# Step sizes of a state-space layer in two row groups, spread by both row halves of the array; the masks moved behind the first exponent

## The chip, the cores and the metric

The kernel runs on the 8 cores of one Trainium2 chip. Each core computes 8 of the 64 images and shares nothing with the others; the time is that of the slowest core, in microseconds on the device. Each core has TensorE (matrix products, which land in the 8 PSUM banks), VectorE, ScalarE, GpSimd (POOL) and SyncE (SP, which issues the transfers here). The time before is 194.44 us, the median of three runs (194.22 to 194.57).

## The reference

A tower of four layers on 5 tokens per image and 256 channels: a tokenizer, a state space with a mixture of experts, two attentions with feed-forwards, and a last attention with a last feed-forward, with a norm behind each part. The change lies in the state space alone:

```
u, res = split(x @ W_in);  u = silu(conv3(u))              # 512 channels d
dt, Bm, Cm = split(u @ W_x)                                 # 16, 16 and 16 columns
delta = softplus(dt @ W_dt + b_dt);  A = -exp(A_log)        # delta: step sizes, per token and channel
deltaA  = exp(delta[b,l,d] * A[d,n])                        # n: 16 states
deltaBu = delta[b,l,d] * u[b,l,d] * Bm[b,l,n]
h = deltaA[t] * h + deltaBu[t];  y[t] = sum_n h * Cm[t]     # one step after the other, t = 0 to 4
y = (y + u * D) * silu(res);  out = y @ W_out
```

## The kernel before

Each engine has its own program, written out by hand in the order in which it works; the engines wait on each other by counted signals. Fillers (`keep_warm`, L367: products of zeros, 512 columns wide, whose results nobody reads) are written into TensorE's program where it would wait.

In the state space the 40 tokens of a core (8 images of 5 steps, N) lie on rows, or columns, next to 512 channels. `dt @ W_dt` (L506) puts 40 rows of 512 channels into bank 0; ScalarE takes the absolute value, exp and log of it (L1544 to L1548), VectorE the largest value of a row (`reach`, L908 by L1077) and the softplus (L1087 to L1094), which gives `delta`, 40 rows of 512. `du` is `delta` times u turned to rows (L508, L1099). `padded_d` holds both, on 128 rows of which 88 are zero.

The recurrence runs on 128 rows, one for each pair of state and image (16 by 8), with 512 channels as columns. To bring a step t there, TensorE multiplies `padded_d` with a matrix `at_step` of zeros and ones (L524, `to_states`): for `delta` this is a spread, for `du` an inflow, nine of them in all, each into a bank of its own. VectorE then forms the exponent's argument (L1107), ScalarE the exp (L1552), VectorE two operations for the new state (L1114, L1117), and TensorE reads the step out, four products of 8 columns (L529). B and C are spread to the 128 rows by two products (L514) and cut to the own image by masks (`b_own`, `c_own`, `b_at`, L1081 to L1084); `b_at` scales h_0 on ScalarE (L1557) and the inflows. When y is whole (L1130, L1132), TensorE multiplies with W_out (L561), the residual gives z (L1135), a norm follows (L392, L913 to L917, with six fillers of the next stage behind it), and the experts begin with L406.

```
dve.wait_ge(*S.given("bc_spread"))                                            # L1080
tt(b_own, BANK[2][:, 0:N], sm("own8"), ALU.mult).then_inc(*did())
...
pe.matmul(BANK[bank], at_step[:, t], x, start=True, stop=True).then_inc(S[signal], 1)   # L524
```

Of the kernel before, what the change touches and what calls it, by code (L numbers as in the profile page):

```python
# [10 lines left out]
ALU = mybir.AluOpType  # L11
# [6 lines left out]
P = 128  # L18
# [20 lines left out]
DI = 512  # L39
DIT = DI // P  # L40
NS = 16
RANK = 16
# [26 lines left out]
def columns(parts):  # L69

    out, at = {}, 0
    for name, kt, width in parts:
# [35 lines left out]
                    "mod gk gs gv gproj",  # L108
    "pe_state_space": "u_in res_in xdt bc w_dt u_turned bc_spread reach_sum spread_1 inflow_0 spread_2 inflow_1 spread_3 inflow_2 y_0 spread_4 inflow_3 y_1 inflow_4 y_2 y_3 y_4 w_out",
    "pe_experts": "gate moe",  # L110
# [7 lines left out]
                     "gagg A_bound",  # L118
    "dve_state_space": "u_read u_conv xdt_copied reach c_own b_at delta du arg_1 arg_2 h_1 arg_3 h_2 arg_4 h_3 h_4 gated_0 gated_1",
    "dve_experts": "gate_shift moe_acc",  # L120
# [14 lines left out]
    "act_last_ffn": "f1_silu*2 fx_0_0 fx_0_1 fx_1_0 fx_1_1 out_rstd",  # L135
    "pool": "filler h_zero xdt_one steps_zero d_zero pr1_far s2_zero o2_zero keep",
}
# [48 lines left out]
def tower(nc, small, packed, steps, first, w_tok, w_mam, w_exp, w_l1, w_l2, w_f3, w_l3, w_f1, w_fh, w_fs, out):  # L186
    ctx = ExitStack()
    with ctx:
        def sb(name, cols, dt=F32):
            return ctx.enter_context(nc.sbuf_tensor(name, [P, cols], dt))  # L190
# [92 lines left out]
        kept = s_(DI)  # L283
        padded_d = sb("padded_d", 2 * DI)
        delta_p, du_p = (view(padded_d, i * DI, DI) for i in range(2))
        dt_a, dt_e, dt_l, dt_w, dt_s, delta, du = (x[0:N] for x in (hs[3], hs[4], hs[2], decay[3], decay[4], delta_p, du_p))
        s2_ = Scratch(WF3, N_F3)
        u_raw, u, sres, skip, tap1, tap2 = (s2_(DIT, N) for _ in range(6))
        s2_(7 * DIT * N)
        posA = s2_(DI)  # L290
        b_own, c_own, b_at = s2_(N), s2_(N), s2_(L)
        bc, reach, bound = s2_(N, rows=slice(0, BC)), s2_(1, rows=slice(0, N)), s2_(1)
        xdt1 = sb("xdt1", N)
        STEPS = sb("steps", (L + 1) * P)
        at_step = STEPS[:, :].rearrange("p (l x) -> p l x", l=L + 1)


# [65 lines left out]
        def _(pe):  # L363
# [126 lines left out]
            def state_space():  # L490
# [14 lines left out]
                pe.wait_ge(*S.given("xdt_copied"))  # L505
                pe.matmul(BANK[0][0:N, :], xdt1[:, :], w["W_dt"][:, 0], start=True, stop=True).then_inc(S["w_dt"], 1)  # L506
                for m in range(DIT):
                    ins = pe.matmul(BANK[5][0:N, m * P:(m + 1) * P], u[:, m], ident, start=True, stop=True)  # L508
                ins.then_inc(S["u_turned"], 1)
                keep_warm(3, 6)  # L510
                pe.wait_ge(*S.given("bc_copied"))
                for i in range(2):
                    r = slice(C_ROW * i, C_ROW * i + NS)
                    ins = pe.matmul(BANK[2 + 2 * i][:, 0:N], SM[r, SMALL["spread8"][0]:SMALL["spread8"][0] + P], bc[r],  # L514
                                    start=True, stop=True)
                ins.then_inc(S["bc_spread"], 1)

                pe.wait_ge(*S.given("steps_in", 16))
                pe.wait_ge(*S.given("reach"))
                pe.matmul(BANK[3][:, 0:1], at_step[0:N, L], reach, start=True, stop=True).then_inc(S["reach_sum"], 1)  # L520
# [16 lines left out]
                to_states(0, du_p, 0, "inflow_0")  # L537
                to_states(7, delta_p, 2, "spread_2")
                to_states(5, du_p, 1, "inflow_1")
                pe.wait_ge(*S.given("arg_1"))  # L540
                to_states(6, delta_p, 3, "spread_3")
                pe.wait_ge(*S.given("h_0"))
                to_states(0, du_p, 2, "inflow_2")
                pe.wait_ge(*S.given("sres"))
                pe.wait_ge(*S.given("c_own"))
                read_out(0)
                pe.wait_ge(*S.given("arg_2"))
                to_states(7, delta_p, 4, "spread_4")
                pe.wait_ge(*S.given("h_1"))
                to_states(5, du_p, 3, "inflow_3")  # L550
                read_out(1)
                pe.wait_ge(*S.given("h_2"))
                to_states(0, du_p, 4, "inflow_4")
                read_out(2)
                read_out(3)
# [347 lines left out]
        def _(dve):  # L903
# [148 lines left out]
            def state_space():  # L1052
# [21 lines left out]
                dve.wait_ge(*S.given("xdt_one"))  # L1074
                copy(xdt1[0:RANK], BANK[2][0:RANK, 0:N]).then_inc(*did("xdt_copied"))
# [4 lines left out]
                dve.wait_ge(*S.given("bc_spread"))  # L1080
                tt(b_own, BANK[2][:, 0:N], sm("own8"), ALU.mult).then_inc(*did())  # L1081
                tt(c_own, BANK[4][:, 0:N], sm("own8"), ALU.mult).then_inc(*did("c_own"))
                dve.wait_ge(*did.latest())
                reduce(b_at, b_own.rearrange("p (b l) -> p l b", l=L), ALU.add).then_inc(*did("b_at"))  # L1084
# [3 lines left out]
                stt(dt_s, BANK[0][0:N, :], 0.0, dt_e, ALU.max, ALU.add).then_inc(*did())  # L1088
                dve.wait_ge(*did.latest())
# [8 lines left out]
                dve.wait_ge(*did.latest())  # L1098
                tt(du, delta, BANK[5][0:N, :], ALU.mult).then_inc(*did("du"))  # L1099
                ts(bound, bound, A_MOST, None, ALU.mult).then_inc(*did())  # L1100
# [3 lines left out]
                def exponent(t):  # L1104

                    dve.wait_ge(*S.given(f"spread_{t}"))
                    stt(decay[t], posA, bound, BANK[(None, 6, 7, 6, 7)[t]], ALU.min, ALU.mult).then_inc(*did(f"arg_{t}"))  # L1107

                def step(t):
                    dve.wait_ge(*S.given(f"decay_{t}"))  # L1110
                    if t == 1:
                        dve.wait_ge(*S.given("h_0"))
                    dve.wait_ge(*did.latest())
                    tt(kept, decay[t], hs[t - 1], ALU.mult).then_inc(*did())  # L1114
                    dve.wait_ge(*did.latest())
                    dve.wait_ge(*S.given(f"inflow_{t}"))
                    stt(hs[t], BANK[(0, 5, 0, 5, 0)[t]], b_at[:, t:t + 1], kept, ALU.mult, ALU.add).then_inc(*did(f"h_{t}"))  # L1117

                exponent(1)
                exponent(2)  # L1120
                step(1)
# [346 lines left out]
        def _(act):  # L1468
# [66 lines left out]
            def state_space():  # L1535
                act.wait_ge(*S.given("u_conv"))
                act_fn(u, u_raw, ACT.Silu).then_inc(*did("u"))
                act.wait_ge(*S.given("res_in"))
# [4 lines left out]
                act.wait_ge(*S.given("w_dt"))  # L1543
                act_fn(dt_a, BANK[0][0:N, :], ACT.Abs).then_inc(*did("dt_abs"))  # L1544
# [3 lines left out]
                act_fn(dt_l, dt_e, ACT.Ln, bias=sm("one", rows=N)).then_inc(*did("dt_log"))  # L1548

# [6 lines left out]
                act.wait_ge(*S.given("b_at"))  # L1556
                act_fn(hs[0], BANK[0], ACT.Copy, scale=b_at[:, 0:1]).then_inc(*did("h_0"))  # L1557
                for t in range(2, L):
# [132 lines left out]
        def _(pool):  # L1691
# [10 lines left out]
            pool.memset(STEPS[:, :], 0.0).then_inc(*did("steps_zero"))  # L1702
            pool.memset(padded_d[:, :], 0.0).then_inc(*did("d_zero"))

            def attention1():
# [19 lines left out]
        def _(sync):  # L1725
# [154 lines left out]
```

## Time and profile before

| | |
|---|---|
| median of three runs | 194.44 us |
| the profiled execution | 194.47 us |
| its slowest core's span (core 4) | 192.7 us (189.0 to 192.7 on the eight) |
| TensorE busy, weight loads busy | 178.7 us (93%), 114.1 us (59%) |
| VectorE, ScalarE, GpSimd busy | 79.1 us (41%), 54.6 us (28%), 4.5 us (2%) |
| fillers among TensorE's time (L367) | 48.6 us, 173 products |
| state space up to z on core 4 | 37.8 to 64.3 us |

TensorE is busy nearly all the time, but a quarter of that are fillers, which do no work of the reference: its share says little about what sets the time. What does is read from the chain of waits and from the idle time of VectorE in the stage itself. PEclk is the clock that TensorE was granted, 1.00 for 2.4 GHz and 0.50 for 1.2 GHz. An fp32 product appears as two passes in the rows, each with its weight load.

### The profile page before, as it was taken

To read this page: it belongs to the slowest core of one execution; us is meant where nothing else is said; L and a number is where in the kernel's file an instruction comes from. 1 tells how busy PE (TensorE), PEld (TensorE's weight loads), DVE (VectorE), ACT (ScalarE), POOL (GpSimd) and SP (SyncE) were. 2 spreads that over 40 slices of the span, in tenths; PEclk is the share of its full clock that TensorE was granted. 3 is DMA by queue.
4 is the path that set the end of the run, shared out by engine and by line. 5 is a ranking of instruction groups with operands and counts; after the bars stand their busy time and mean duration, and the time that the engine had idled before them with its cause. 6 is when DMAs were issued, how large, how long until landed. Compare 5 with 4: busy or idle time off the path is not lost.

```text
span 192.7 us, 2868 instructions; the slowest of 8 cores (189.0 to 192.7 us)
## 1 busy us (share of the span) xinstructions
PE 178.7 (93%) x1163; PEld 114.1 (59%) x1176; DVE 79.1 (41%) x257; ACT 54.6 (28%) x130; POOL 4.5 (2%) x16
## 2 busy tenths in 40 slices
PE   7889999999998999999999996899999999899981
PEld 3566787784468744455765553557446957565650
DVE  0057575436695144232363426021462661412123
ACT  2045202444320132122013222106445553501031
POOL 5000000000000000000000200000000000000000
PEclk9999999999999579999999999579999999999999
DMA  6999999999999999999999930000000000000000
GB/s 160 245 318 366 327 336 364 331 321 333 368 340 320 312 345 326 345 325 336 364 310 326 341 126 0 3 0 0 0 3 0 0 0 0 3 0 3 0 0 9
DMA packets 3520, 36.64 MB, mean 190 GB/s; under 512 B 404, under 2 KB 572, under 8 KB 1588
## 3 DMA queue, kind: packets, MB, share of 16 engines
q1 hardware_dynamic: 3508, 36.47, 57.0%
q8 instruction: 9, 0.15, 0.3%
q14 instruction: 3, 0.02, 0.1%
HBM read 36.43 MB, written 0.04 MB: 189 GB/s over the span
## 4 chain that ended last, share of the span: by engine, by line
PE 81%; DVE 9%; DMA 4%; issue 2%; ACT 2%; SPq 1%; DVEq 0%; ACTq 0%
PE bank L367 18%; PE bank L385 9%; PE bank L861 8%; PE bank L581 5%; PE bank L392 5%; PE bank L372 5%; PE bank L524 4%; DMA SM<-in_small 4%; PE bank L406 4%; PE bank L597 3%; PE bank L529 2%; PE bank L742 2%; PE bank L561 1%; PE bank L847 1%; PE bank L890 1%
## 5 line engine op out<-in xcount | busy, mean ns | idle before, releaser
L367 PE MATMUL bank<-filler 128*128 128x512 bf16 x173 | 48.6, 406 | 2.6 <-POOL filler L1694 1.3
L367 PEld LDWEIGHTS bank<-filler 128*128 128x128 bf16 x186 | 18.3, 110 | 17.1 <-issue 4.1
L1473 ACT ACT_TABLE_LOAD x12 | 15.4, 1283 | 0.9 <-PEq L1873 0.7
L861 PE MATMUL bank<-BIG,SCR 128*64 128x256 f32 x128 | 14.9, 383 | 0.6 <-DVE SCR L1426 0.6
L861 PEld LDWEIGHTS bank<-BIG,SCR 128*64 128x64 f32 x128 | 9.0, 137 | 5.2 <-issue 1.5
L581 PE MATMUL bank<-BIG,H 128*64 128x384 f32 x64 | 11.0, 490 | 0.0
L1484 ACT ACTIVATE SQ<-Z 128x80 f32<-128x80 f32 x6 | 1.6, 269 | 27.8 <-DVE Z L920 19.3
L524 PE MATMUL bank<-padded_d,steps 128*128 128x512 f32 x18 | 8.5, 607 | 0.7 <-DVE padded_d L1094 0.7
L385 PE MATMUL bank<-H,MAM 128*128 128x128 f32 (+1 forms) x72 | 8.5, 277 | 0.0
L385 PEld LDWEIGHTS bank<-H,MAM 128*128 128x128 f32 x72 | 8.2, 192 | 0.5 <-issue 0.5
L392 PEld LDWEIGHTS bank<-Z,SM 128*128 128x128 f32 x32 | 4.7, 205 | 4.9 <-DVE Z L920 1.6
L581 PEld LDWEIGHTS bank<-BIG,H 128*64 128x64 f32 x64 | 4.5, 141 | 5.0 <-issue 4.8
L392 PE MATMUL bank<-Z,SM 128*128 128x40 f32 (+1 forms) x32 | 5.3, 294 | 1.7 <-DVE Z L924 0.7
L385 PE MATMUL bank<-WF,TOK 128*128 128x128 f32 x48 | 6.8, 284 | 0.1
L385 PEld LDWEIGHTS bank<-WF,TOK 128*128 128x128 f32 x48 | 5.9, 191 | 1.0 <-DVE WF L960 0.4
L421 PE MATMUL bank<-WL 128*128 128x288 f32 (+1 forms) x20 | 5.8, 433 | 0.5 <-DMA WL<-in_first 0.4
L1682 ACT ACTIVATE SCR<-SCR 128x256 f32<-128x256 f32 x4 | 1.7, 416 | 16.0 <-DVE SCR L1431 16.0
L597 PE MATMUL bank<-BIG,SCR 128*64 128x256 f32 x48 | 5.8, 386 | 0.0
L529 PEld LDWEIGHTS bank<-WF,SCR 128*128 128x128 f32 x40 | 5.0, 192 | 1.4 <-issue 1.4
L1426 DVE COPY SCR<-bank 128x256 f32<-128x256 f32 x6 | 2.5, 424 | 7.6 <-PE bank L847 7.6
L524 PEld LDWEIGHTS bank<-padded_d,steps 128*128 128x128 f32 x18 | 3.1, 190 | 4.1 <-issue 2.4
L421 PEld LDWEIGHTS bank<-WL 128*128 128x128 f32 (+1 forms) x20 | 4.0, 206 | 2.6 <-DMA WL<-in_first 1.7
(334 smaller groups left out, 258.6 us busy)
## 6 DMA issues: line engine op xcount, KB each, us to landing
BIG<-in_w_exp SPq DMA_DIRECT2D x4, 2304.0 KB, 36.0
BIG<-in_w_fh SPq DMA_DIRECT2D x3, 2304.0 KB, 15.9
WL<-in_w_l SPq DMA_DIRECT2D x1, 4096.0 KB, 56.7
MAM<-in_w_l SPq DMA_DIRECT2D x1, 2192.0 KB, 21.7
MAM<-in_w_mam SPq DMA_DIRECT2D x1, 2176.0 KB, 19.4
TOK<-in_w_f SPq DMA_DIRECT2D x1, 2048.0 KB, 36.8
WF<-in_w_f SPq DMA_DIRECT2D x1, 1729.0 KB, 15.4
TOK<-in_w_tok SPq DMA_DIRECT2D x1, 1536.0 KB, 14.7
```

Of the source, the lines that this page charges most:

```text
L367: pe.matmul(BANK[bank], filler[:, 0:P], filler[:, :], start=True, stop=True)
L372: ins = pe.matmul(out, w[:, k, m * P:(m + 1) * P], x[:, k], start=(k == 0), stop=(k == kt - 1))
L385: ins = pe.matmul(out, w[:, k, (at + i) * P:(at + i + 1) * P], over(x[:, k], times), start=(k == 0), stop=(k == CT - 1))
L392: ins = pe.matmul(out, inv256, x[:, k], start=(k == 0), stop=(k == CT - 1))
L406: ins = pe.matmul(out[g * G:(g + 1) * G, 0:n], x[k], w[:, k, at[g]:at[g] + n], start=(start and k == 0), stop=(stop and k == kt - 1))
L421: ins = pe.matmul(BANK[m][:, 0:NP], conv_in[0:r, k, m * P:(m + 1) * P], conv_in[0:r, k, C:], start=(k == 0), stop=(k == KCT - 1))
L524: pe.matmul(BANK[bank], at_step[:, t], x, start=True, stop=True).then_inc(S[signal], 1)
L529: ins = pe.matmul(tokens(BANK[1][:, m * N:(m + 1) * N])[:, :, t], hs[t][:, m * P:(m + 1) * P], tokens(c_own)[:, :, t], start=True, stop=True)
L581: ins = pe.matmul(BANK[bank][g * G:(g + 1) * G, 0:HID], x[k], w[2 * j + g][name][:, k], start=(k == 0), stop=(k == CT - 1))
L597: ins = pe.matmul(BANK[7][g * G:(g + 1) * G, 0:C], gT[j % 2][:, i, g * G:(g + 1) * G], w[2 * j + g]["W2"][:, i], start=(j == 0 and i == 0) ...
L861: ins = pe.matmul(BANK[bank + chunk][og * G:(og + 1) * G, 0:C], a[:, j, g], wh[name][:, 4 * g + j, at:at + C], start=(n == 0), stop=(n == 7))
L1473: act.preload_act_table_set(name)
```

## The change

- The 512 channels are cut in two groups of 256. `dt @ W_dt` becomes two products, into rows 0 to 63 and 64 to 127 of bank 0; u is turned in the same way. The softplus, `reach` and `du` then work on 104 rows (64 and 40) of 256 columns, where rows 40 to 63 hold nothing of use.
- `to_states` becomes two products, one on rows 0 to 63 of the array and one on rows 64 to 127, each with 256 columns into a bank of its own. An operand of VectorE or ScalarE reads both banks by one access of two parts (`pair`). `at_step` is loaded twice, to rows 0 and 64.
- The masks move on VectorE from ahead of the softplus to behind the first exponent; their products share bank 1, one after the other.
- Some signals are shared: the spread of step 2 is signalled with the inflow behind it, that of step 3 and 4 too. Inflow 2 and 3 are issued earlier.
- Fillers: fewer ahead of the first spread (12 become 5), 16 new ones between and behind the read-outs.
- `u` gets a buffer of its own, cleared by GpSimd, with 64 columns for each of its four parts.

On TensorE, from the spreads to W_out (padded_d: step sizes and du; L524 and L553 are `to_states`, L529 and L559 the read-outs, L561 and L593 W_out). Before:

```order
L524 MATMUL bank<-padded_d,steps 128x512 x6
L529 MATMUL bank<-WF,SCR 128x8 x4
L524 MATMUL bank<-padded_d,steps 128x512 x2
L529 MATMUL bank<-WF,SCR 128x8 x4
L524 MATMUL bank<-padded_d,steps 128x512
L529 MATMUL bank<-WF,SCR 128x8 x12
L561 MATMUL bank<-WF,MAM 128x120 x8
```

and with the change (L382 are the fillers):

```order
L553 MATMUL bank<-padded_d,steps 128x256 x16
L559 MATMUL bank<-WF,SCR 128x8 x4
L382 MATMUL bank<-filler 128x512 x2
L553 MATMUL bank<-padded_d,steps 128x256 x2
L559 MATMUL bank<-WF,SCR 128x8 x4
L382 MATMUL bank<-filler 128x512 x4
L559 MATMUL bank<-WF,SCR 128x8 x4
L382 MATMUL bank<-filler 128x512 x4
L559 MATMUL bank<-WF,SCR 128x8 x4
L382 MATMUL bank<-filler 128x512 x3
L559 MATMUL bank<-WF,SCR 128x8 x4
L382 MATMUL bank<-filler 128x512 x3
```

Eight of the nine spreads and inflows now stand ahead of the first read-out, and fillers stand behind each read-out.

On VectorE, from the masks to the first two exponents' arguments (L1081, L1082 and the reduction to 5 columns are the masks; L1107 and L1133 the arguments). Before:

```order
L1081 TENSOR_TENSOR WF<-bank,SM 128x40
L1082 TENSOR_TENSOR WF<-bank,SM 128x40
L908 TENSOR_REDUCE WF<-WF 128x5
L1087 TENSOR_SCALAR SCR<-SCR 40x512
L1088 SCALAR_TENSOR_TENSOR SCR<-bank,SCR 40x512
L1090 TENSOR_TENSOR SCR<-SCR 40x512
L1094 TENSOR_TENSOR padded_d<-SCR 40x512
L1096 RECIPROCAL WF<-bank 128x1
L1099 TENSOR_TENSOR padded_d<-padded_d,bank 40x512
L1100 TENSOR_SCALAR WF<-WF 128x1
L1107 SCALAR_TENSOR_TENSOR SCR<-WF,bank 128x512 x2
```

and with the change:

```order
L1113 TENSOR_SCALAR SCR<-SCR 104x256
L1114 SCALAR_TENSOR_TENSOR SCR<-bank,SCR 104x256
L1116 TENSOR_TENSOR SCR<-SCR 104x256
L1120 TENSOR_TENSOR padded_d<-SCR 104x256
L1122 RECIPROCAL WF<-bank 128x1
L1125 TENSOR_TENSOR padded_d<-padded_d,bank 104x256
L1126 TENSOR_SCALAR WF<-WF 128x1
L1133 SCALAR_TENSOR_TENSOR SCR<-WF,bank 128x512
L1147 TENSOR_TENSOR WF<-bank,SM 128x40
L1148 TENSOR_TENSOR WF<-bank,SM 128x40
L940 TENSOR_REDUCE WF<-WF 128x5
L1133 SCALAR_TENSOR_TENSOR SCR<-WF,bank 128x512
```

The three masks have moved from ahead of the softplus to between the first and the second argument.

The core of the diff:

```diff
-                pe.matmul(BANK[0][0:N, :], xdt1[:, :], w["W_dt"][:, 0], start=True, stop=True).then_inc(S["w_dt"], 1)
-                for m in range(DIT):
-                    ins = pe.matmul(BANK[5][0:N, m * P:(m + 1) * P], u[:, m], ident, start=True, stop=True)
+                for g in range(2):
+                    ins = pe.matmul(BANK[0][g * G:(g + 1) * G, 0:HALF_DI], xdt1[:, :], w["W_dt"][:, 0, g * HALF_DI:(g + 1) * HALF_DI],
+                                    start=True, stop=True)
+                ins.then_inc(S["w_dt"], 1)
+                pe.wait_ge(*S.given("up_zero"))
+                for m in range(2):
+                    for g in range(2):
+                        ins = pe.matmul(BANK[5][g * G:(g + 1) * G, m * P:(m + 1) * P], up[:, 2 * g + m], ident, start=True, stop=True)
                 ins.then_inc(S["u_turned"], 1)
-                keep_warm(3, 6)
...
-                def to_states(bank, x, t, signal):
-                    pe.matmul(BANK[bank], at_step[:, t], x, start=True, stop=True).then_inc(S[signal], 1)
+                def to_states(place, x, t):
+                    bank, side = place
+                    for half in range(2):
+                        r = slice(half * G, (half + 1) * G)
+                        ins = pe.matmul(BANK[bank + half][:, side * HALF_DI:(side + 1) * HALF_DI], at_step[r, t], x[r], start=True, stop=True)
+                    return ins
...
-                keep_warm(9, 6)
+                keep_warm(4, 6)
                 pe.wait_ge(*S.given("delta"))
-                to_states(6, delta_p, 1, "spread_1")
+                to_states(SPREAD[1], delta_p, 1).then_inc(S["spread_1"], 1)
...
+                to_states(SPREAD[2], delta_p, 2)
+                to_states(INFLOW[1], du_p, 1).then_inc(S["spread_2"], 1)
...
                 read_out(2)
+                keep_warm(4, 0)
                 read_out(3)
+                keep_warm(3, 0)
                 read_out(4)
+                keep_warm(3, 0)
...
-                    stt(decay[t], posA, bound, BANK[(None, 6, 7, 6, 7)[t]], ALU.min, ALU.mult).then_inc(*did(f"arg_{t}"))
+                    stt(halves(decay[t]), halves(posA), bound, pair(*SPREAD[t]), ALU.min, ALU.mult).then_inc(*did(f"arg_{t}"))
...
-            sync.dma_start(STEPS[0:N, :], steps).then_inc(S["steps_in"], 16)
+            for g in range(2):
+                sync.dma_start(STEPS[g * G:g * G + N, :], steps).then_inc(S["steps_in"], 16)
```

## Rows read from the trace of the kernel before

**Rows 1.** Spans and granted clocks of the cores.

```profile
core 3: 191.8 us, clock 0.970
core 4: 192.7 us, clock 0.964
core 5: 189.0 us, clock 0.976
```

**Rows 2.** Chain of waits, 30 to 70: start us, us, what.

```profile
42.65 0.91 PE bank L506 x2
...
45.58 0.20 DVE WF L1081
...
46.15 0.32 DVE SCR L1087
...
47.83 0.70 DVE padded_d L1094
...
48.57 5.42 PE bank L524 x12
...
56.59 0.79 PE bank L529 x8
...
61.59 2.64 PE bank L561 x16
...
66.64 2.56 PE bank L367 x6
```

**Rows 3.** Timeline of ScalarE: start us, us, engine, line, operation, count [idle].

```profile
43.28 0.20 ACT L1542 ACTIVATE WF<-bank 48x40 f32<-48x40 f32 x1
43.60 0.59 ACT L1544 ACTIVATE SCR<-bank 40x512 f32<-40x512 f32 x1
```

**Rows 4.** Timeline of VectorE in the recurrence.

```profile
49.84 0.75 DVE L1107 SCALAR_TENSOR_TENSOR SCR<-WF,bank 128x512 f32<-128x512 f32 x1 [0.41 <-PE bank L524]
51.45 0.75 DVE L1107 SCALAR_TENSOR_TENSOR SCR<-WF,bank 128x512 f32<-128x512 f32 x1 [0.86 <-PE bank L524]
52.33 0.69 DVE L1114 TENSOR_TENSOR SCR<-SCR 128x512 f32<-128x512 f32 x1
...
61.02 0.24 DVE L1130 TENSOR_TENSOR WF<-bank,WF 128x80 f32<-128x80 f32 x1 [1.15 <-PE bank L529]
```

**Rows 5.** Groups by line and shape: busy us, mean ns of one, idle before.

```profile
L1431 DVE TENSOR_TENSOR SCR<-bank,BIG 128x256 f32<-128x256 f32 x4 | 1.7, 424 | 6.7 <-PE bank L861 6.7
...
L1676 ACT ACTIVATE SCR<-SCR 128x256 f32<-128x256 f32 x2 | 0.8, 417 | 1.1 <-DVE SCR L1444 1.1
```

**Rows 6.** Timeline of TensorE: products with W_in, the experts' column halves, fillers behind.

```profile
37.83 3.80 PE L385 MATMUL bank<-H,MAM 128*128 128x120 f32 x32
...
85.03 2.81 PE L597 MATMUL bank<-BIG,SCR 128*64 128x256 f32 x24
...
88.00 0.59 PE L367 MATMUL bank<-filler 128*128 128x512 bf16 x2 [0.16 <-issue]
```

**Rows 7.** Timeline of all engines, the norm behind the experts.

```profile
89.05 0.24 DVE L920 TENSOR_TENSOR Z<-bank,H 128x80 f32<-128x80 f32 x1 [0.73 <-PE bank L616]
...
91.71 0.45 PE L629 MATMUL bank<-H,TOK 128*16 128x40 f32 x8
```

**Rows 8.** Core 4: busy us by stretch (PEclk after POOL), and line L735.

```profile
40.00:60.00 20.00, 19.09 (x109) 11.88 (x108) 14.78 (x31) 7.16 (x12) 0.00 (x0) 1.00 1.01 341
60.00:72.00 12.00, 11.17 (x64) 7.64 (x66) 3.74 (x20) 2.31 (x6) 0.00 (x0) 0.72 0.98 327
118.00:130.00 12.00, 10.04 (x75) 5.80 (x75) 3.06 (x10) 2.11 (x6) 0.00 (x0) 0.72 0.01 1
...
L735 PE MATMUL bank<-SCR x32: 218/304/325, 120.7 to 121.8; 40*64 40x40 f32 x32
```

**Rows 9.** Core 3: the same stretch behind the read-outs.

```profile
60.00:72.00 12.00, 11.39 (x78) 8.83 (x78) 5.12 (x20) 1.68 (x6) 0.00 (x0) 0.86 0.99 329
```

**Rows 10.** Core 5: line L735, ns min/median/max, first and last start.

```profile
L735 PE MATMUL bank<-SCR x32: 218/226/247, 120.1 to 120.8; 40*64 40x40 f32 x32
```

More of the change, by code:

```diff
@@ L40 @@
 DIT = DI // P
+HALF_DI = DI // 2
+TWO = G + N
 NS = 16
@@ L118 @@
                      "gagg A_bound",
-    "dve_state_space": "u_read u_conv xdt_copied reach c_own b_at delta du arg_1 arg_2 h_1 arg_3 h_2 arg_4 h_3 h_4 gated_0 gated_1",
+    "dve_state_space": "u_read u_conv xdt_copied reach delta du arg_1 c_own b_at arg_2 h_1 arg_3 h_2 arg_4 h_3 h_4 gated_0 gated_1",
     "dve_experts": "gate_shift moe_acc",
@@ L283, in tower @@
         kept = s_(DI)
-        padded_d = sb("padded_d", 2 * DI)
-        delta_p, du_p = (view(padded_d, i * DI, DI) for i in range(2))
-        dt_a, dt_e, dt_l, dt_w, dt_s, delta, du = (x[0:N] for x in (hs[3], hs[4], hs[2], decay[3], decay[4], delta_p, du_p))
+        padded_d = sb("padded_d", 2 * HALF_DI)
+        delta_p, du_p = (view(padded_d, i * HALF_DI, HALF_DI) for i in range(2))
+        dt_a, dt_e, dt_l, dt_w, dt_s, delta, du = (x[0:TWO, 0:HALF_DI] for x in (hs[3], hs[4], hs[2], decay[3], decay[4], delta_p, du_p))
         s2_ = Scratch(WF3, N_F3)
-        u_raw, u, sres, skip, tap1, tap2 = (s2_(DIT, N) for _ in range(6))
+        u_raw, sres, skip, tap1, tap2 = (s2_(DIT, N) for _ in range(5))
+        up = view(sb("up", DIT * G), 0, DIT, G)
+        u = up[:, :, 0:N]
         s2_(7 * DIT * N)
@@ L291, in tower, with halves, pair @@
         b_own, c_own, b_at = s2_(N), s2_(N), s2_(L)
-        bc, reach, bound = s2_(N, rows=slice(0, BC)), s2_(1, rows=slice(0, N)), s2_(1)
-        xdt1 = sb("xdt1", N)
+        bc, reach, bound = s2_(N, rows=slice(0, BC)), s2_(1, rows=slice(0, TWO)), s2_(1)
+        xdt1 = sb("xdt1", G)
         STEPS = sb("steps", (L + 1) * P)
         at_step = STEPS[:, :].rearrange("p (l x) -> p l x", l=L + 1)
+        def halves(ap):
+            return ap.rearrange("p (o x) -> p o x", o=2)
+        def pair(bank, side):
+            return halves(PSUM[:, 512 * bank:512 * (bank + 2)])[:, :, side * HALF_DI:(side + 1) * HALF_DI]
+        SPREAD = {1: (6, 0), 2: (2, 0), 3: (6, 0), 4: (4, 0)}
+        INFLOW = {0: (4, 1), 1: (2, 1), 2: (6, 1), 3: (4, 1), 4: (2, 1)}
         e_ = Scratch(SCR, N_SCR)
@@ L1074, in state_space @@
                 dve.wait_ge(*S.given("xdt_one"))
-                copy(xdt1[0:RANK], BANK[2][0:RANK, 0:N]).then_inc(*did("xdt_copied"))
+                copy(xdt1[0:RANK, 0:N], BANK[2][0:RANK, 0:N]).then_inc(*did("xdt_copied"))
                 dve.wait_ge(*S.given("dt_abs"))
@@ L1098, in state_space @@
                 dve.wait_ge(*did.latest())
-                tt(du, delta, BANK[5][0:N, :], ALU.mult).then_inc(*did("du"))
+                tt(du, delta, BANK[5][0:TWO, 0:HALF_DI], ALU.mult).then_inc(*did("du"))
                 ts(bound, bound, A_MOST, None, ALU.mult).then_inc(*did())
@@ L1543, in state_space @@
                 act.wait_ge(*S.given("w_dt"))
-                act_fn(dt_a, BANK[0][0:N, :], ACT.Abs).then_inc(*did("dt_abs"))
+                act_fn(dt_a, BANK[0][0:TWO, 0:HALF_DI], ACT.Abs).then_inc(*did("dt_abs"))
                 act.wait_ge(*did.latest())
@@ L1547, in state_space @@
                 act.wait_ge(*did.latest())
-                act_fn(dt_l, dt_e, ACT.Ln, bias=sm("one", rows=N)).then_inc(*did("dt_log"))
+                act_fn(dt_l, dt_e, ACT.Ln, bias=sm("one", rows=TWO)).then_inc(*did("dt_log"))
                 def exponential(t):
@@ L1556, in state_space @@
                 act.wait_ge(*S.given("b_at"))
-                act_fn(hs[0], BANK[0], ACT.Copy, scale=b_at[:, 0:1]).then_inc(*did("h_0"))
+                act_fn(halves(hs[0]), pair(*INFLOW[0]), ACT.Copy, scale=b_at[:, 0:1]).then_inc(*did("h_0"))
                 for t in range(2, L):
@@ L1703, in _ @@
             pool.memset(padded_d[:, :], 0.0).then_inc(*did("d_zero"))
+            pool.memset(up, 0.0).then_inc(*did("up_zero"))
             def attention1():
```

55 lines of the change are left out of this document (28 added, 27 removed).

## The prediction

> **What bounds the kernel now.** I read the spans of the cores first [rows 1]: the time is the slowest core's, core 4 with 192.7 us, and core 5 needs 189.0 on the same program. The profiled execution took 194.47 us, so 1.77 us lie around core 4's span, and it stands at the median of the runs (194.44). Then the chain of waits of core 4 through the state space [rows 2]. It goes from the product with W_dt (42.65) over ScalarE and VectorE to the step sizes (47.83 to 48.52), through the products that spread them (48.57), and ends with the read-outs (eight passes in 0.79), the product with W_out (61.59) and the fillers of the norm (66.64 to 69.20). Between 48 and 60 the chain names TensorE, since it walks back along a full queue, but the time is set by VectorE: its rows [rows 4] show it late for the second exponent (0.86 us idle before 51.45), and from 52.33 on it stands still nowhere until the last read-out (1.15 us idle before 61.02). So until 52.33 the state space is a chain of latencies, and afterwards it is VectorE's work.
>
> The windows by core are the third view [rows 8 to 10]. The granted clock is 1.00 from 40 to 60 and 0.72 from 60 to 72 on core 4 [rows 8], 0.86 from 60 to 72 on core 3 [rows 9]; the other cores read alike, and each falls once here, from 2.4 to 1.2 GHz. What TensorE did before it fell were the read-outs L529, of 8 columns each, and a wait for VectorE. In 118 to 130 core 4 fell again (0.72, [rows 8]) and core 5 did not: its passes of L735 take 0.226 us at the median, those of core 4 0.304 [rows 8, 10]. That separates them: from L735 (120.7 and 120.1) to the end core 4 needs 72.0 us and core 5 68.9.
>
> **The change part by part.** Step sizes move from 40 rows of 512 to 104 rows of 256. A VectorE operation on 512 columns takes 0.7 (0.70 in [rows 2]), one on 128 rows of 256 columns 0.42 [rows 5]; on ScalarE the absolute value's 0.59 [rows 3] becomes 0.42 [rows 5]. Counted from core 4's times:
> - W_dt: two passes over 512 columns end at 43.56 [rows 2]. The column halves of the experts already run side by side: 24 passes of 256 columns take 2.81 us, 0.117 each [rows 6], where a pass of 512 needs 0.43 by [rows 2] (0.91 for two, their start included), so one of 256 half of that, 0.21. Two halves of two passes then need three of 0.21, 0.64 in all. ScalarE gains only 0.1 by it, as its copy of B and C holds it until 43.48 [rows 3].
> - Absolute value, reduction and addition: 0.17 and 0.26 less. Exponent and logarithm end at about 44.8 and stay ahead of VectorE.
> - Masks: VectorE now waits for the spread of B and C until 45.58 and spends 0.57 on three operations before it goes on at 46.15 [rows 2]. After the change, with the reduction at 43.95 and the addition of 0.7 done at 44.5, it goes straight on. The four operations from 46.15 to the step sizes at 48.52 [rows 2] took 2.4; at half the columns, 0.27 for the first and 0.42 for three, 1.5. Step sizes: 46.05 in place of 48.52, a gain of 2.5.
> - Spreading to states: L524 takes two passes of 0.43 each time (the six of the first stretch last 5.42, [rows 2]). Row halves are not shown in this trace. Side by side a pair costs 0.43 in a row of pairs and 0.64 alone; one after the other 0.85. I take the first end, nearest to what the column halves do in [rows 6]. VectorE's own work up to the first exponent (reciprocal, du, bound) ends at 46.7, so the first exponent starts at 46.75, not 49.84 [rows 4]: gain 3.1.
> - First exponent to first step: the masks now stand here, 0.57, where 0.86 were idle, so most of them costs nothing. Second exponent: signalled with the inflow behind it, at 48.1 by my times; masks end at 48.05, so neither waits much. ScalarE's h_0 now waits for the masks: 48.05 plus the exponent still running gives 48.2 to 48.9, and step 1 needs it. Step 1 starts at 48.9, not at 52.33: gain 3.4.
> - From there to the last h VectorE has the same twelve operations of 512 columns without a gap [rows 4]; two banks in one access I price like one. Nothing gained, nothing lost.
> - TensorE must stay ahead. Nine spreads cost 0.43 each and not 0.85, 3.8 us less in all; 16 fillers come in, 0.21 each at the full clock (six take 2.56 at half, [rows 2]), 3.4 us. Read-out 3 starts by 55.0 and read-out 4 finds its queue empty when h_4 is there, at 56.44. The last three fillers, 0.64, stand ahead of W_out, whose operand is ready 0.57 after the read-out: 0.1 lost.
> - Without cost: twelve fillers before the spreads become five, where TensorE waits anyway; the extra copy of steps stands ahead of MAM on SP's queue, but the chain of waits names no transfer from 30 to 70, where MAM is used; the clearing of `up` is the last of POOL's opening run, which works beside the tokenizer. Should the load of MAM become late by that copy, it would be by one issue.
>
> So the chain gains 3.4, less 0.1. What the clock does is the second term. On core 4, W_out takes 2.64 for 16 products [rows 2]; 32 like it took 3.80 at the full clock [rows 6], so 1.90. From its end at 64.23 to the end of the fillers at 69.20 are 4.97; the same norm in the experts goes from z at 89.05 to the next product at 91.71 [rows 7], 2.66. If the clock stays up, 0.74 and 2.3 are gained, 3.0 together. On core 3 the fall is half as long (0.14 of the stretch lost against 0.28, [rows 8, 9]), so 1.5.
>
> The 16 fillers stand exactly where TensorE had the read-outs and the wait before it fell, so I take it that it does not fall there. Core 4: 192.7 - 3.3 - 3.0 = 186.4; core 3: 191.8 - 3.3 - 1.5 = 187.0. With 1.77 around them 188.2 to 188.8; I take 188.5. The second fall near 121 can come out otherwise, as the work stands earlier: without it on cores 3 and 4 the slowest is near 185.5 (187.2 in time), with its long form (3.1 by core 4 against core 5) on core 3 about 188.5 (190.3).
>
> In the rows, the fillers behind the experts' column halves wait 0.16 us for nothing that the profile shows [rows 6]. The Trainium skill, TensorEngine Tiling (Array Packing), Tiling Modes, says that changing the tiling mode, other than changing the tile, drains the engine; the trace agrees with 0.16. This change adds four such changes after the step sizes. If all stood on the path, that would be 0.6 and the time 189.1; I count nothing, since TensorE waits for VectorE at each of them.
>
> **Rivals.**
> - *The clock falls as before.* For it: read-outs and waits remain between the fillers, and every core fell. Then only the chain's 3.4 is left, and fillers at half clock (0.43) put three of them, 1.3, ahead of W_out against 0.57 of cover: 0.7 lost. Core 4: 192.7 - 3.4 + 0.7 = 190.0, time 191.8; between that and 191.1 if it falls after these fillers.
> - *Row halves run one after the other* (the change does not do what it says). Nothing in this trace shows two row halves in parallel with moving operands this long. A spread then costs 0.85 as before, the second exponent waits until 49.5, step 1 starts at 50.3, and TensorE with its fillers becomes the bound: nine spreads, five read-outs of 0.8 and the fillers bring the last read-out to 60.5, against 61.0. Gain 0.5 on the chain: 194.0 if the clock falls, 190.9 if it stays. Against it: [rows 6] for column halves. The Trainium skill, TensorE: Matmul & The Clock Gate, Part 3, also has matmuls in distinct row groups run concurrently, 3.07 times as fast for four; no row here shows it.
> - *Slower: the fall comes early.* The spreads gave TensorE 7.7 us of passes (nine times 0.85) from 48.57 [rows 2] to the last read-outs and give it 3.8 now. If it falls before read-out 1 (51.7 in my times), 14 fillers at 0.43 and four read-outs at twice their 0.79 [rows 2] take 12.4 us on TensorE alone: with the last three fillers behind the read-out, that ends at 62.8, 1.8 later than now, and W_out and norm run slow as before: about 196. It decides from a fall before read-out 2; a later one is the first rival. Against it: from 40 to 60 the clock was 1.00 [rows 8], through waits and fillers alike, and fillers now stand between all read-outs.
>
> **How the numbers follow.** Clock stays up 57%, at 188.5 with its own range of 187.0 to 190.3; falls as before 25%, 191.1 to 191.8; row halves one after the other 11%, 190.9 to 194.0; early fall 7%, about 196. From 186.9 to 192.0 holds the first two and half of the third. About 0.2% is what a measurement of this kernel tells from no change. Faster are the first two and most of the third, 0.90; the same a small part of the third with a falling clock, 0.03; slower 0.07.
>
> **What would show it.** Step sizes (delta) at 46.0 on core 4 and VectorE without the wait ahead of them; pairs of row halves at 0.43; the first exponent near 46.8, the first step near 48.9, h_4 near 56.4; the clock at 1.0 in the twelve microseconds after the read-outs on all cores; from W_out's end to the first product of the experts 2.7 us. If the spreads show 0.85, the third case holds; if the clock shows 0.72 again, the second. The forecast is wrong altogether if VectorE's operations on two banks take longer than 0.75, or if a read-out waits behind fillers.

## Result and profile after

The changed kernel's undisturbed runs took 185.79, 187.15 and 188.28 us against 194.22 to 195.04 before, a ratio of 0.9601 [0.9552, 0.9651], so 186.7 us of 194.44. A later measurement gave 0.9614 [0.9548, 0.9680], 186.9 us. It is faster; the forecast of 188.5 was 1.8 us too high, and 186.7 lies 0.2 below the low end of its range; its interval, 185.7 to 187.7 us, reaches to both sides of that end. (In some runs one die is held at a lower clock from end to end; they are left out of the comparisons, and of a few experiments below only one or two runs, or the undisturbed cores of a profile, remain.)

The profiled execution took 187.15 us, 1.85 of them around the slowest core's span. Spans by core, after, which answer to [rows 1]:

```profile
core 0: 185.2 us, clock 0.986
...
core 3: 185.2 us, clock 0.987
core 4: 183.3 us, clock 0.998
...
core 7: 185.3 us, clock 0.987
```

Core 4, the slowest before with 192.7, is now the fastest; the slowest are those with the lowest mean clock. The page of after, of its slowest core 7: span, busy times, the granted clock in 40 slices, and the fillers.

```profile
span 185.3 us, 2943 instructions; the slowest of 8 cores (183.3 to 185.3 us)
...
PE 174.4 (94%) x1205; PEld 112.0 (60%) x1205; DVE 77.6 (42%) x257; ACT 53.9 (29%) x130; POOL 4.3 (2%) x17
...
PEclk9999999999999999999999999699999999999998
...
L382 PE MATMUL bank<-filler 128*128 128x512 bf16 x195 | 52.2, 391 | 1.3 <-POOL filler L1726 1.3
```

TensorE's share hardly moved (93 to 94%), and it has more fillers (195 on core 7, 173 before on core 4): busy shares say nothing of a gain of 7 us. The clock's row does: one dip, near 116, and none near 60. The chain of waits of core 4, after, answers to [rows 2]; columns as there:

```profile
45.42 0.44 DVE padded_d L1120
45.85 0.04 issue
45.90 4.06 PE bank L553 x32
49.96 0.99 PE bank L559 x8
...
51.39 0.63 PE bank L553 x4
...
57.02 0.79 PE bank L559 x8
57.81 0.66 PE bank L382 x3
58.47 1.99 PE bank L593 x16
...
61.88 1.29 PE bank L382 x6
63.18 0.34 PE bank L421 x8
```

Step sizes are there at 45.86 in place of 48.53, W_out (L593) ends at 60.46 in place of 64.23, and the fillers of the norm at 63.17 in place of 69.20. VectorE's timeline of core 4, after, answers to [rows 4]: the two first arguments, the first step, the last step and the first sum behind the read-outs.

```profile
46.76 0.75 DVE L1133 SCALAR_TENSOR_TENSOR SCR<-WF,bank 128x512 f32<-128x512 f32 x1 [0.25 <-PE bank L553]
...
48.12 0.75 DVE L1133 SCALAR_TENSOR_TENSOR SCR<-WF,bank 128x512 f32<-128x512 f32 x1
...
49.00 0.69 DVE L1140 TENSOR_TENSOR SCR<-SCR 128x512 f32<-128x512 f32 x1
...
55.78 0.75 DVE L1143 SCALAR_TENSOR_TENSOR SCR<-bank,WF,SCR 128x512 f32<-128x512 f32 x1
...
57.85 0.24 DVE L1161 TENSOR_TENSOR WF<-bank,WF 128x80 f32<-128x80 f32 x1 [1.31 <-PE bank L559]
```

The idle 0.86 ahead of the second argument [rows 4] is gone, and an access to two banks costs 0.75 as one did. Busy time by stretch with the granted clock (the number behind POOL), of core 4 after, then of core 3; they answer to [rows 8, 9]:

```profile
60.00:72.00 12.00, 11.95 (x80) 5.76 (x80) 5.04 (x21) 4.00 (x9) 0.00 (x0) 1.00 0.96 323
112.00:124.00 12.00, 10.29 (x98) 7.06 (x100) 3.85 (x14) 4.36 (x12) 0.00 (x0) 1.00 0.16 62
```

```profile
60.00:72.00 12.00, 12.00 (x83) 5.95 (x81) 5.04 (x21) 4.00 (x9) 0.00 (x0) 1.00 0.96 324
112.00:124.00 12.00, 10.37 (x84) 5.69 (x82) 3.88 (x15) 3.49 (x9) 0.00 (x0) 0.86 0.12 46
```

Behind the read-outs all eight cores keep 1.00. In the second attention cores 0, 3 and 7 fall, the other five do not; before, cores 0 to 4 did (0.86, and 0.72 on core 4, from 118 to 130). Line L767 (L735 before) divides core 4's gain, and answers to [rows 8, 10]:

```profile
L767 PE MATMUL bank<-SCR x32: 217/226/247, 114.4 to 115.2; 40*64 40x40 f32 x32
```

It starts at 114.4, before at 120.7: 6.3 us earlier. From there to the end core 4 needs 68.9, where it needed 72.0: 3.1 more, which the sum of the prediction did not take.

### The profile page after: what moved, and what is told of

It is laid out like the page before. It is cut to its first block, busy times and chain, and to the rows that moved or that the text cites. A ratio compares the mean times of both kernels' runs of the same rounds, so it can differ in the third digit from the quotient of the medians.

```text
span 185.3 us, 2943 instructions; the slowest of 8 cores (183.3 to 185.3 us)
## 1 busy us (share of the span) xinstructions
PE 174.4 (94%) x1205; PEld 112.0 (60%) x1205; DVE 77.6 (42%) x257; ACT 53.9 (29%) x130; POOL 4.3 (2%) x17
## 4 chain that ended last, share of the span: by engine, by line
PE 82%; DVE 7%; DMA 5%; ACT 3%; issue 1%; SPq 1%; DVEq 0%; ACTq 0%
PE bank L382 20%; PE bank L400 9%; PE bank L893 8%; PE bank L613 6%; PE bank L387 5%; PE bank L407 5%; DMA SM<-in_small 5%; PE bank L421 4%; PE bank L629 3%; PE bank L553 3%; PE bank L559 2%; PE bank L774 2%; PE bank L879 1%; PE bank L922 1%; SPq L1763 1%
## 5 line engine op out<-in xcount | busy, mean ns | idle before, releaser
L382 PE MATMUL bank<-filler 128*128 128x512 bf16 x195 | 52.2, 391 | 1.3 <-POOL filler L1726 1.3
L382 PEld LDWEIGHTS bank<-filler 128*128 128x128 bf16 x195 | 18.8, 109 | 15.7 <-issue 2.1
L407 PEld LDWEIGHTS bank<-Z,SM 128*128 128x128 f32 x32 | 4.2, 188 | 4.9 <-DVE Z L952 1.6
L436 PE MATMUL bank<-WL 128*128 128x288 f32 (+1 forms) x20 | 6.3, 466 | 0.4 <-DMA WL<-in_first 0.3
L559 PEld LDWEIGHTS bank<-WF,SCR 128*128 128x128 f32 x40 | 5.1, 191 | 1.1 <-issue 0.7
L1211 DVE SCALAR_TENSOR_TENSOR SCR<-SCR,bank 128x384 f32<-128x384 f32 x4 | 2.5, 614 | 7.4 <-ACT SCR L1602 5.8
L559 PE MATMUL bank<-WF,SCR 128*128 128x8 f32 x40 | 5.0, 251 | 0.0
```

The lines of the kernel that those rows point to most:

```text
L382: pe.matmul(BANK[bank], filler[:, 0:P], filler[:, :], start=True, stop=True)
L407: ins = pe.matmul(out, inv256, x[:, k], start=(k == 0), stop=(k == CT - 1))
L436: ins = pe.matmul(BANK[m][:, 0:NP], conv_in[0:r, k, m * P:(m + 1) * P], conv_in[0:r, k, C:], start=(k == 0), stop=(k == KCT - 1))
L559: ins = pe.matmul(tokens(BANK[1][:, m * N:(m + 1) * N])[:, :, t], hs[t][:, m * P:(m + 1) * P], tokens(c_own)[:, :, t], start=True, stop=True)
```

## Experiments

Theories at the start: the new fillers hold the clock behind the read-outs and the shorter chain gives the rest; against it, that the clock holds because the work stands earlier or denser anyway, or that the chain's gain is small. And for the spread of the executions: that the falls in other places make it, or that executions differ whatever the clock does. All edits are against the changed kernel unless said.

**The changed kernel again.** 

> The changed kernel once more, as the base for the next three. Spans of single cores were 183.0 to 186.5 us so far. Theory C (the second fall of the clock, in attention 2 near 115 us, comes or stays away by core and by execution): the cores that do not fall there read 183.3 to 184.0, the others 1.6 to 3.1 more, and the slowest core of an execution is one that fell, 185 to 186.5, or 184 where none did; time 185.8 to 188.3. Rival D (the change itself has removed the long form of that fall): no core above 185.4 and time at most 187.2 in every round.

One undisturbed run, 187.01. In the profiled execution three of the six undisturbed cores (0, 2, 7) fell near 115, not the three of the first profile, and have spans of 184.9 to 185.5 with it; those without it 183.4 to 184.2. Which cores fall changes from execution to execution.

**Without the 16 fillers.**

```diff
-                keep_warm(2, 0)
...
-                keep_warm(4, 0)
...
-                keep_warm(4, 0)
...
-                keep_warm(3, 0)
...
-                keep_warm(3, 0)
```

> The changed kernel without the 16 fillers between and behind the read-outs. Theory K (the fillers hold the clock at 2.4 GHz behind the read-outs, worth 1.5 to 3.0 us on top of the chain's 3.2): the granted clock falls on every core in the 12 us behind the read-outs, to 0.72 or 0.86 of that stretch, and the time is 1.5 to 3.0 us above the changed kernel, 188.5 to 190.5. Rival L (the shorter chain alone keeps TensorE from falling, the fillers do nothing): the clock reads 1.00 there on all cores and the time equals the changed kernel's within 0.3 us, or lies 0.1 below, for the last three fillers that stand ahead of W_out.

191.62 us in the one undisturbed run, above the 188.5 to 190.5 expected. Chain of core 4 in this kernel:

```profile
55.46 3.60 PE bank L559 x16
...
59.66 3.77 PE bank L588 x16
...
66.74 0.34 PE bank L421 x8
```

Two read-outs take 3.60 where one took 0.79, W_out 3.77 for 1.99, and the experts begin 3.56 later, of which 0.46 is there already when the spreads start (46.36 for 45.90): the fall costs core 4 some 3.1, about what it cost in the kernel before. All four undisturbed cores fell among the read-outs, between 53 and 55, and stayed low until 61 or later; core 4 had 0.61 from 52 to 64. So the fillers hold the clock, and the earlier and denser chain alone does not: without them the fall comes even earlier than in the kernel before, where it began between 60 and 65.

**The kernel before with fillers behind its read-outs.** Against the kernel before:

```diff
+                keep_warm(4, 3)
...
+                keep_warm(3, 3)
...
+                keep_warm(3, 3)
```

> The kernel before with 4, 3 and 3 fillers behind its read-outs 2, 3 and 4, as the changed kernel has them, and nothing else. Theory T (fillers alone hold the clock, but TensorE has no room for them while a spread takes 0.85): no fall behind the read-outs; the last read-out ends about 1.1 us later than before, W_out and norm are 3.0 shorter; cores that had the fall gain 1 to 2 us. Rival U (the clock stays only where spreads, fillers and read-outs alternate all along): it falls there on some or all cores as before, and the spans are 0.5 to 2 us above the kernel before.

190.33 us (191.06 and 189.59), ratio 0.9843 [0.9595, 1.0091]: the time alone does not decide, as the runs of before beside it lay far apart. The rows decide: no core fell behind the read-outs. Spans are 187.3 to 188.4, and 189.1 and 189.3 on the two cores that fell in the second attention. So ten fillers alone hold the clock in the kernel before too, but at a price: on core 4 the first sum follows the last step (start to start) after 3.18 us, where it followed after 1.90.

**Both products of a spread on one row half.**

```diff
-                        r = slice(half * G, (half + 1) * G)
+                        r = slice(0, G)
```

> The changed kernel with both products of each spread on rows 0 to 63 of the array (the second group's step sizes are left out, channels 0 to 255 are spread twice); the count, the size and the banks of the products stay. Theory R (two row halves run side by side, one half alone does not): the 32 passes of the first stretch, 4.06 us in the changed kernel, take 32 times 0.21, 6.8 us; the second exponent's argument waits for its spread by about 1 us, and the last read-out ends some 2 to 3 us later than 57.8 on core 4; spans of cores that fall nowhere 185.5 to 186.5. Rival S (what made the spreads shorter is the half width and the weight loads ahead, not the row halves): 4.1 to 4.5 us and spans as in the changed kernel.

195.83 us, the median of 195.15 (profiled, spans 187.0 to 193.4) and 196.51. Chain of core 4 in this kernel, its second argument and first step, then core 5's stretches (granted clock behind POOL):

```profile
46.08 7.17 PE bank L553 x32
...
60.74 0.79 PE bank L559 x8
```

```profile
49.84 0.75 DVE L1133 SCALAR_TENSOR_TENSOR SCR<-WF,bank 128x512 f32<-128x512 f32 x1 [1.26 <-PE bank L553]
50.72 0.69 DVE L1140 TENSOR_TENSOR SCR<-SCR 128x512 f32<-128x512 f32 x1
```

```profile
45.00:55.00 10.00, 9.91 (x48) 7.68 (x47) 7.50 (x17) 2.71 (x5) 0.00 (x0) 1.00 1.06 367
55.00:70.00 15.00, 15.00 (x64) 11.55 (x63) 3.61 (x8) 0.41 (x1) 0.00 (x0) 0.54 0.96 335
```

The same 32 passes take 7.17 here and 4.06 in the changed kernel: side by side they run 1.77 times as fast. The second argument waits 1.26 for its spread and the first step starts at 50.72; the prediction's rival of row halves in sequence had 49.5 and 50.3. The last read-out of core 4 ends at 61.53, 3.7 later than in the changed kernel (2 to 3 were expected) and no earlier than in the kernel before (its sum started at 61.02, [rows 4]). The two cores that fell nowhere have spans of 187.0 and 187.3, above the 185.5 to 186.5 expected. Cores 1 and 5 fell near 56, ahead of the last three read-outs, and needed 193.4 and 193.0: here, with TensorE's queue full, the early fall of the prediction's third rival exists, on two cores of eight; no profile of the changed kernel shows it. (Core 2's 192.4 comes from falls in the tokenizer and the second attention.)

**Masks back ahead of the step sizes.**

The three operations of VectorE and their waits go back behind `reach`, from behind the first argument:

```diff
+                dve.wait_ge(*S.given("bc_spread", 2))
+                tt(b_own, BANK[1][:, 0:N], sm("own8"), ALU.mult).then_inc(*did())
+                tt(c_own, BANK[1][:, G:G + N], sm("own8"), ALU.mult).then_inc(*did("c_own"))
+                dve.wait_ge(*did.latest())
+                reduce(b_at, b_own.rearrange("p (b l) -> p l b", l=L), ALU.add).then_inc(*did("b_at"))
```

> The changed kernel with the three masks back in their old place ahead of the softplus; all else as changed. Theory M (the masks' move is worth its 0.57 us): step sizes end at 46.4 in place of 45.85 on core 4, step 1 starts at 49.5 in place of 49.0, time 0.5 us above the changed kernel. Rival O (the second exponent waits for its shared signal at 48.1 anyway, and ScalarE's h_0 then starts earlier): step 1 within 0.2 us, no difference in time.

187.94 and 187.71 us, beside 187.01 for the changed kernel: with one fall alone worth some 2 us on the slowest core, the times cannot show half a microsecond, and the rows must. VectorE of core 4 in this kernel, masks, first and second argument, first step:

```profile
44.38 0.20 DVE L1113 TENSOR_TENSOR WF<-bank,SM 128x40 f32<-128x40 f32 x1
...
47.31 0.75 DVE L1138 SCALAR_TENSOR_TENSOR SCR<-WF,bank 128x512 f32<-128x512 f32 x1 [0.25 <-PE bank L553]
48.67 0.75 DVE L1138 SCALAR_TENSOR_TENSOR SCR<-WF,bank 128x512 f32<-128x512 f32 x1 [0.61 <-PE bank L553]
49.55 0.69 DVE L1145 TENSOR_TENSOR SCR<-SCR 128x512 f32<-128x512 f32 x1
```

The first step stands at 49.55, with the move at 49.00, though the reduction began 0.13 later there: 0.55 to 0.7 of the chain's 3.3 is the masks' new place. They fill what would be the idle 0.61.

**Fillers in the second attention.** Against the changed kernel, behind its product for v:

```diff
                 ins.then_inc(S["v2"], 1)
+                keep_warm(5, 0)
```

> The changed kernel with five fillers more, in attention 2, where TensorE waits 1.47 us for the softmax before it turns its result (near 112 us). Theory C: it falls near 115 because of that wait and the short products around it, so with the fillers no core falls there; every span is 183.3 to 184.0 and the time 185.2 to 185.8 in every round, 0.5 to 1.5 us below the changed kernel's median. Rival P (the fall there has another cause, or the fillers delay what they stand ahead of): cores still read 185 and more, or all spans grow by 0.2 to 0.5.

185.69 and 185.32 us; every core between 182.8 and 183.9, and in the profile no fall from 105 to 130 on any. (In the other runs one undisturbed core still reads 185.4, at a mean clock of 0.986; that run was not profiled.) The same edit in the kernel before:

> The kernel before with the five fillers in attention 2 and nothing else. Theory C: no core falls near 121; cores 1.6 to 3.1 us lower where it fell, so all cores of an undisturbed die read 187.6 to 190 instead of 188 to 192.6, and only the fall behind the read-outs is left. Rival W (that fall follows from the earlier one, or is placed by something else than the wait): some cores still read 0.72 or 0.86 from 118 to 130 and 191 to 192.6 us.

192.60 us, ratio 0.9925 [0.9877, 0.9972]. Cores 4 and 5 of this kernel, two stretches each:

```profile
60.00:72.00 12.00, 11.39 (x57) 8.13 (x58) 2.98 (x16) 1.42 (x6) 0.00 (x0) 0.57 0.95 328
118.00:130.00 12.00, 11.56 (x99) 6.40 (x96) 4.75 (x16) 3.96 (x9) 0.00 (x0) 1.00 0.01 1
```

```profile
60.00:72.00 12.00, 11.39 (x71) 7.50 (x72) 4.83 (x23) 3.42 (x8) 0.00 (x0) 0.86 0.95 328
118.00:130.00 12.00, 11.85 (x109) 7.89 (x107) 2.59 (x10) 4.41 (x13) 0.00 (x0) 1.00 0.00 1
```

No core falls a second time. What is left is the first fall, short on five cores (187.4 to 187.9) and long on three (190.5 to 190.8, above the 190 expected): the long form costs 3 us more, and the slowest core is one that has it.

**More executions, with and without that edit.** 

> The changed kernel once more, beside the next one and against the kernel before. Theory C (the granted clock falls a second time, near 115, on some cores of some executions, and that alone lifts the slowest core from about 184 to 185-186.5): its median lies at 186.5-187.5, its executions spread over 185.8 to 188.3, and those whose slowest core shows a mean clock under 0.990 are the long ones. Theory D (executions and chips differ by that much whatever the clock does): the long ones show no lower clock than the short ones. Ratio to the kernel before 0.955-0.965 by both.

> The changed kernel with five fillers of 512 columns behind the second attention's value product, in more executions. Theory C: no core falls at 112 to 124, every core's span stays at 182.8-184.4, and the median is 185.3-186.2, 0.7-1.5 under the changed kernel's in the same call. Theory D: it spreads as the changed kernel does, and its median is within 0.4 of it.

The changed kernel: 186.67, 186.94, 186.97, 187.76, and two, which the ratio leaves out, of 190.08 and 190.52 with one core each at 188.3 and 188.7. Span and mean clock go together throughout: cores at 0.993 and above have 182.8 to 183.8 us, those at 0.986 to 0.988 have 184.2 to 185.4, one at 0.981 186.0, those at 0.969 188.3 and 188.7. So the spread goes with the falls. With the second attention filled: 185.29, 185.30, 185.42, but also 187.41, 190.22 and 190.81 (one core each at 188.4 and 189.0 in the last two), ratio 0.9548 [0.9484, 0.9613], which the changed kernel's 0.9614 [0.9548, 0.9680] overlaps. My numbers for it missed: no core of the profiled execution (187.41) fell in the second attention, yet core 0 needed 185.6. It fell in the tokenizer, TensorE's stretch there beside core 1's:

```profile
12.00:18.00 6.00, 6.00 (x28) 4.77 (x29) 3.53 (x10) 2.57 (x9) 0.00 (x0) 0.72 1.02 330
```

```profile
12.00:18.00 6.00, 6.00 (x35) 4.12 (x35) 5.01 (x16) 4.13 (x14) 0.00 (x0) 1.00 1.00 336
```

**Fillers in that third place too**, three behind the tokenizer's convolution:

```diff
+                keep_warm(3, 6)
                 pe.wait_ge(*S.given("small_in", 16))
```

> The changed kernel with the five fillers in attention 2 and three more in the tokenizer, where TensorE waits 0.7 us and more for the class token's first values (near 11 us). Theory C (each fall follows a wait among short products; with fillers in both waits no core falls before the last product): every core of an undisturbed die reads 182.8 to 184.0 and the time is 185.2 to 185.8. Rival V (three fillers there delay the tokenizer): spans 0.2 to 0.6 above the variant with five.

> The changed kernel with fillers in the two other places where a core was seen to fall (three behind the convolution of the tokenizer, five in the second attention), in more executions. Theory C (what is left between the changed kernel's executions is those falls): every core at 182.7-184.5, median 185.3-186.2, ratio to the kernel before 0.952-0.958. Theory D (executions differ whatever the clock does): 186.7-188.3 as the changed kernel, ratio 0.958-0.964.

The first measurement: 185.60 to 186.18 us in four runs, ratio 0.9615 [0.9510, 0.9720], its runs of before again far apart. The second: 185.19 to 185.94 in six runs, ratio 0.9562 [0.9517, 0.9607]. All cores lie between 182.7 and 184.4 in all ten, and none fell before the last microseconds in the two profiles. It is the steadiest kernel here: 185.6, where the changed kernel has about 187; the intervals of the two ratios overlap, but of the changed kernel's ten undisturbed executions in three measurements only one (185.79) lies among these ten. With the second attention alone filled the best executions are as short (185.29), but three of six were not. So the falls make the spread: filled in these two places, they and the long executions are gone together.

**The kernel before with fillers in all three places.**

> The kernel before with fillers in all three places: four, three and three behind its read-outs 2, 3 and 4, three behind the tokenizer's convolution, five in the second attention. What is then left between it and the changed kernel with all its fillers is the state space alone, at the full clock in both. Theory X (the two terms add: chain 3.2, clock the rest): no fall on any core, spans 187.0-188.5, median 189.0-190.3, so 3.5-4.3 over the changed kernel with all fillers, of which some 1.2 is that its read-outs wait for its fillers, and 2.5-3.2 the chain. Theory Y (the chain's gain is mostly lost elsewhere, the clock is nearly all): under 2 over it.

190.17 us (189.78 to 190.63), ratio 0.9797 [0.9745, 0.9848]; no fall, spans 187.2 to 188.8. VectorE of core 4 in this kernel, last step and first sum behind the read-outs; then the same of the changed kernel with all fillers.

```profile
59.38 0.75 DVE L1122 SCALAR_TENSOR_TENSOR SCR<-bank,WF,SCR 128x512 f32<-128x512 f32 x1
62.57 0.24 DVE L1135 TENSOR_TENSOR WF<-bank,WF 128x80 f32<-128x80 f32 x1 [2.43 <-PE bank L530]
```

```profile
55.85 0.75 DVE L1145 SCALAR_TENSOR_TENSOR SCR<-bank,WF,SCR 128x512 f32<-128x512 f32 x1
57.90 0.24 DVE L1163 TENSOR_TENSOR WF<-bank,WF 128x80 f32<-128x80 f32 x1 [1.30 <-PE bank L560]
```

With the clock at 1.00 in both, 4.54 us are left: on core 4 the last step stands 3.53 earlier, and the sum behind it follows after 2.05 and not 3.19, since there the fillers delay the read-outs by 1.1. The two terms are separate: the chain 3.3 to 3.5, which stays with the clock held on both sides, and the clock the rest; and in this program it is the shorter spreads that make room on TensorE for the fillers.

## Why the prediction was right and wrong

- **Step sizes**: 46.05 forecast, 45.86 measured; absolute value, reduction and the rest at 0.36 to 0.44 on 104 rows of 256, as the nearest rows said.
- **Spreads**: side by side, as taken. Alone a pair costs 0.63 (0.64 forecast); in a row 0.51 (4.06 over eight), where 0.43 was forecast. No reader was late by it. The Trainium skill, TensorE: Matmul & The Clock Gate, Part 3, has matmuls in distinct row groups run concurrently, 3.07 times as fast for four; the runs agree for two, with 1.77.
- **First argument, first step, last h**: 46.75, 48.9 and 56.44 forecast, 46.76, 49.00 and 56.53 measured (VectorE's operations from the first step to the last h are ten in the rows, not twelve, which changes no time). The masks do fill the wait, and are worth the 0.55 to 0.7 above. The sum behind the read-outs stands 3.2 earlier, 3.3 forecast.
- **Drains**: behind products of 40 rows a filler still shows 0.16 of idle time for "issue", here on core 4:

```profile
115.55 0.38 PE L382 MATMUL bank<-filler 128*128 128x512 bf16 x1 [0.16 <-issue]
```

  The Trainium skill, TensorEngine Tiling (Array Packing), Tiling Modes, lets the engine drain where the mode changes; the trace agrees there. At the four new places the chain shows no such idle time, 0.04 for issue at most. But the two read-outs right behind spreads take 0.99 (49.96 and 52.03 in the chain), the other three 0.79, and before one right behind spreads took 0.79 too [rows 2]: 0.2 more where the mode has just changed, inside the read-outs (no run shows whether that is the drain). VectorE stood still nowhere by it between 48.12 and 56.53, so that nothing was right to count.
- **First fall**: gone on all cores, by the fillers (shown by the kernel without them). It was less alike before than the prediction had it: 0.57 from 60 to 72 on core 2. From the first sum (57.85) to the end of the norm's fillers (63.17) are 5.3 us, before 8.2 (61.02 to 69.20): 2.9 where 3.0 was forecast. The two terms together put L767 6.3 us earlier, as the forecast's sum has it. The last three fillers ahead of W_out cost 0.05 and not 0.1: it starts 0.62 after that sum (57.85), before 0.57.
- **The step that failed** is the last one before the result: 192.7 - 3.3 - 3.0 = 186.4 and 191.8 - 3.3 - 1.5 = 187.0 carry over, for the rest of the program, the falls that cores 4 and 3 had in one execution of before. On core 4 that was the second fall with 3.1 us, and it came out at 183.3; this fall was named, with 185.5 (187.2 in time) if it stays away on cores 3 and 4, but not taken into the value. On core 3 it was a third fall that I had not looked for, in the tokenizer, and that the sum so put at nothing. Core 3 of the kernel before, then core 4, from 10 to 20:

```profile
10.00:20.00 10.00, 8.55 (x39) 5.74 (x39) 5.35 (x17) 4.69 (x15) 0.00 (x0) 0.83 1.02 336
```

```profile
10.00:20.00 10.00, 9.20 (x52) 6.67 (x52) 5.87 (x21) 5.16 (x16) 0.00 (x0) 1.00 1.03 342
```

  Core 3 began the products with W_in, the first of the state space, at 40.04 before and at 38.17 after, and from the first product of L735 (L767 after) to its end it needed 70.5 before and 70.4 after. So its 191.8 held 1.9 us of the tokenizer's fall, and 187.0 less that is about the 185.2 measured. (The 185.5 of the prediction still held them too: cores that fall nowhere read 183.3 to 183.7.)

  In the three profiles of the changed kernel some cores fall in the second attention in the short form (0.86 from 112 to 124; spans 184.2 to 185.5), different cores each time, and none in the tokenizer, so that the slowest core is one short fall above 183.3 and not at 187. How near the result comes to the range's low end is in part luck: the execution whose slowest core read 184.0 gave 185.79, the one whose slowest read 186.5 (clock 0.981) gave 188.28. Cores as slow as the long form that the range allowed for (188.5, time 190.3) came too: 188.3 and 188.7, 190.1 and 190.5. They were not profiled, and as the kernel with the second attention filled has such cores as well (188.4 and 189.0), they may have fallen in the tokenizer.

  In the tokenizer the wait itself differs from core to core. Where it is not filled, five profiled cores fell, after waits of 1.09 to 1.48 us; nine others waited 1.07 to 1.52 and did not fall; all the rest waited less, and none of them fell. In the second attention all cores of the changed kernel wait 1.47 or 1.48, and 10 of the 22 profiled fell. Whether these falls are rarer or shorter after the change than before is not shown: five of eight cores fell in the second attention in the one profile of before, two of eight with its read-outs filled.
- **Rivals**: the clock falls again in the kernel without fillers, only earlier; row halves in sequence and, on two cores, the early fall appear together in the kernel with one row half.

## What to carry to other kernels

Shorter products on TensorE pay twice: they shorten the chain that VectorE waits on, and they make room for fillers among small read-outs. Look at what TensorE does while it waits, and fill it, but only as far as its queue has room (behind the read-outs ten fillers cost the kernel before 1.3 us, 3.18 for 1.90). When the time is that of the slowest of eight cores, list the granted clock of every core in every stretch first, subtract each fall from its core, and build the forecast on the core without falls plus a chance for each fall, not on the core that happened to be slowest in one profile.

## What the runs showed of the hardware

Two cores with the same work and the same wait need not share a fall. Core 4 and core 7 of the changed kernel, ahead of L767 and behind it:

```profile
113.39 0.67 PE L751 MATMUL bank<-SM,SCR 128*128 128x128 f32 x4 [1.47 <-DVE SCR L1309]
...
115.86 1.95 PE L774 MATMUL bank<-WL,SCR 128*64 128x256 f32 x16
```

```profile
113.81 0.67 PE L751 MATMUL bank<-SM,SCR 128*128 128x128 f32 x4 [1.48 <-DVE SCR L1309]
...
116.76 3.05 PE L774 MATMUL bank<-WL,SCR 128*64 128x256 f32 x16
```

Both waited for VectorE, 1.47 and 1.48, and went on with the same products; core 7 was then granted 1.2 GHz, and its sixteen passes took 3.05 in place of 1.95. With that wait filled no profiled core fell there, so the place can be read from a row, and whether it happens in a given execution cannot.
